# Two layers of cross-attention on one core: a set-up ordered by key chunk, and another placing of projections, splits and divisions among the slots

**Profiler page.** One profiled execution on the slowest core, in us unless ns is written; L12 is line 12 of the kernel. 1 busy time (PEld: TensorE's weight loads), 2 busy tenths in 40 slices (PEclk: granted clock), 3 DMA queues, 4 the chain that ended last, 5 costly groups with the idle time before them and its releaser, 6 DMA issues.

```text
span 1484.6 us, 42586 instructions
## 1 busy us (share of the span) xinstructions
PE 1418.8 (96%) x18048; PEld 1132.1 (76%) x18048; DVE 880.3 (59%) x2292; ACT 588.2 (40%) x1194; POOL 678.1 (46%) x662
## 2 busy tenths in 40 slices
PE   5998999999999999999999999999999999999897
PEld 3777777877887778877888778887788777887775
DVE  5156536686366654667546773567636676457673
ACT  2234423453344433445234443344434443344343
POOL 0325224662356533564345633466334563256575
PEclk9999999999999999999999999999999999999999
DMA  9654432344514553236623466133441445221420
GB/s 348 212 191 174 173 126 84 122 157 149 182 64 150 172 196 126 84 131 216 215 79 115 136 202 237 57 123 128 168 151 64 147 140 197 77 64 58 138 67 28
DMA packets 117289, 209.66 MB, mean 141 GB/s; under 512 B 9724, under 2 KB 90492, under 8 KB 116508
## 3 DMA queue, kind: packets, MB, share of 16 engines
q1 hardware_dynamic: 116988, 206.60, 40.5%
q10 hardware_dynamic: 112, 0.34, 0.1%
HBM read 153.96 MB, written 76.57 MB: 155 GB/s over the span
## 4 chain that ended last, share of the span: by engine, by line
PE 81%; DVE 10%; DMA 4%; issue 3%; ACT 1%; POOL 0%; POOLq 0%; SPq 0%; ACTq 0%; DVEq 0%
PE sc_ps L747 19%; PE job_ps L670 18%; PE job_ps L683 17%; PE pv_ps L768 10%; PE max_ps L707 9%; DVE max_ps L989 5%; PE job_ps L783 4%; PE job_ps L795 2%; PE job_ps L813 2%; DVE recip L1010 2%; DMA max_keys<-mask_rows 1%; DVE xt_lo L976 1%; DMA wk_lo<-weights 1%; DVE chunk_max L989 1%; DMA weights<-in_Wk0T_dram 1%
## 5 line engine op out<-in xcount | busy, mean ns | idle before, releaser
L989 DVE CUSTOM_DVE_ANT_0 max_ps<-max_ps,bias_row 112x500 f32<-112x500 f32 x768 | 507.3, 701 | 302.1 <-PE max_ps L707 301.4
L1212 POOL TENSOR_TENSOR acc<-acc,probs 125x448 f32<-125x448 f32 x384 | 444.9, 1181 | 225.8 <-ACT probs L948 225.8
L948 ACT ACTIVATE probs<-sc_ps 125x448 f32<-125x448 f32 x768 | 380.6, 542 | 412.4 <-PE sc_ps L747 276.8
L1212 POOL TENSOR_TENSOR acc<-probs 125x448 f32<-125x448 f32 x128 | 144.7, 1151 | 374.0 <-ACT probs L948 374.0
L747 PE MATMUL sc_ps<-max_rows,max_keys 64*125 64x224 f32 x1536 | 226.8, 270 | 12.1 <-DVE max_rows L1001 9.4
L768 PE MATMUL pv_ps<-probs,vals 125*32 125x112 f32 x6144 | 206.0, 265 | 0.6 <-ACT probs L948 0.5
L747 PEld LDWEIGHTS sc_ps<-max_rows,max_keys 64*125 64x125 f32 x1536 | 171.3, 186 | 17.8 <-DVE max_rows L1001 10.2
L683 PE MATMUL job_ps<-wv_hi,xt_hi 128*125 128x512 f32 x384 | 159.0, 414 | 9.8 <-ACT vals L900 7.6
L768 PEld LDWEIGHTS pv_ps<-probs,vals 125*32 125x32 f32 x6144 | 139.4, 110 | 32.3 <-issue 1.0
L670 PE MATMUL job_ps<-xt_hi,wk_hi 128*128 128x500 f32 x384 | 156.8, 408 | 3.1 <-DVE xt_lo L976 3.1
L683 PE MATMUL job_ps<-wv_lo,xt_hi 128*125 128x512 f32 x384 | 152.1, 396 | 0.0
(11 more groups left out here) (92 smaller groups left out, 2271.4 us busy)
## 6 DMA issues: line engine op xcount, KB each, us to landing
vals<-in_ctx_dram SPq DMA_DIRECT2D x32, 750.0 KB
context_turned<-in_ctxT_dram SPq DMA_DIRECT2D x7, 3000.0 KB, 18.5
mem_hi<-context_hi SPq DMA_DIRECT2D x28, 750.0 KB, 6.8
xt_lo<-context_turned SPq DMA_DIRECT2D x21, 1000.0 KB, 5.2
context_hi<-xt_hi SPq DMA_DIRECT2D x21, 1000.0 KB, 4.6
context_lo<-xt_lo SPq DMA_DIRECT2D x21, 1000.0 KB, 7.5
mem_lo<-context_lo SPq DMA_DIRECT2D x27, 750.0 KB, 4.4
wo<-in_Wo0T_dram SPq DMA_DIRECT2D x8, 1024.0 KB, 9.7
```

The costliest lines, as they stand in the source:

```text
L948: nc.scalar.activation(tile_of(n).rearrange("p j c -> p (j c)"), sc_ps[n % SC][0:TP, 0:W], ACT.Exp).then_inc(s_exp, 1)
L989: nc.vector.tensor_tensor_reduce(out=bank, in0=bank, in1=bias_row[:, layer, c * CW:(c + 1) * CW], scale=1.0, scalar=FLOOR, op0=ALU.add, op ...
L1212: nc.gpsimd.tensor_tensor(acc[0:TP, h, :], first, probs[0:TP, n % RING * W:(n % RING + 1) * W], ALU.add).then_inc(s_acc, 1)
```

**Old kernel.**

| what | before |
|---|---|
| median of 3 runs | 1489.04 us (1487.1 to 1490.89) |
| the profiled execution | 1486.52 us |
| its span | 1484.6 us |
| TensorE matmuls (PE) | 1418.8 us, 96% |
| VectorE (DVE) | 880.3 us, 59% |
| GpSimd (POOL) | 678.1 us, 46% |
| ScalarE (ACT) | 588.2 us, 40% |

**Task.**

```python
def layer0(x, c):                       # x: 56 x 512, c: 1500 x 512
    Q, K, V = x @ Wq0.T + bq, c @ Wk0.T + bk, c @ Wv0.T + bv
    attn = softmax(heads(Q) @ heads(K).T / 4)      # masked
    x = x + merge(attn @ heads(V)) @ Wo0.T + bo
    return layernorm(x) * ln_g + ln_b

def layer1(x, c):
    Q = (layernorm(x) * gamma + beta) @ Wq1.T
    attn = softmax(heads(Q) @ heads(c).T / 4)
    return x + merge(attn @ heads(c)) @ Wo1.T

out = layer1(layer0(x, c), c)           # for each of the 8 sequences
```

**Modification.**

- The set-up goes by the three key chunks: context chunk, value weights, chunk, key weights, chunk are loaded straight to where they are used, without a copy through DRAM. ScalarE makes the high parts of value weights and context alternately, GpSimd the low part of the value weights, VectorE the rest. The query projection moves from the front to behind the fifth value tile, and its weights and `xT` are loaded later.
- In the steady turn, key projections, value projections and splits are put into other slots; `out` and `add` of layer 1 move one unit later. Strings alone in a slot no longer push out its `weigh`.
- `divide` stands in group 2 rather than 0 of a unit whose first stint is empty, but not in those marked `early`.
- In the last units the layer norm goes over two units.

The core of the diff:

```diff
-OPEN = ["spread", "R", "max", "weigh", "sum", "R", "divide"]
-START = [V(j, 0) for j in range(6)] + [K(0, 0), K(1, 0), K(2, 0)] + [x for j in range(6, J) for x in (V(j, 0), "R")] + [K(3, 0)]
-
-
-def plain(one=(), two=(), three=(), **at):
+OPEN = ["spread", "R", "max", "weigh", "sum", "R"]
+START = [V(j, 0) for j in range(5)] + [("Q", ct) for ct in range(KT)] + [V(5, 0), K(0, 0), K(1, 0), K(2, 0)] + \
+    [x for j in range(6, J) for x in (V(j, 0), "R")] + [K(3, 0)]
+
+
+def plain(one=(), two=(), three=(), early=False, **at):
 
     groups = [list(OPEN)]
     for g in range(1, G):
         stint = {1: one, 3: two, 5: three}.get(g, ())
-        groups.append((list(stint) or ["weigh"]) + ["R"] * (g < G - 1) + list(at.get(f"g{g}", ())))
+        groups.append((list(stint) if any(isinstance(x, tuple) for x in stint) else ["weigh", *stint]) + ["R"] * (g < G - 1) + list(at.get(f"g{g}", ())))
+    groups[0 if one or early else 2].append("divide")
...
             ((0, 1, 0), plain((K(7, 0), K(8, 0)), (), (K(9, 0),))),
-            ((0, 2, 0), plain((K(10, 0), K(11, 0)), g3=("q0",), g4=("split", "split"), g5=("split", "split"))),
-            ((0, 3, 0), [["spread", "max", "weigh", "sum", "divide", "split", "split", K(0, 1)],
-                         ["weigh", "split", "split", V(0, 1), V(1, 1), "R"], ["weigh", "split", "split", "R"],
+            ((0, 2, 0), plain((K(10, 0), K(11, 0)), g3=("split",), g4=("split",))),
+            ((0, 3, 0), [["max", "q0", "split", "split", "weigh", "sum", "divide", "split", "split", K(0, 1)],
+                         ["weigh", "spread", "split", "split", V(0, 1), V(1, 1), "R"], ["weigh", "split", "split", "R"],
...
+    out, add = ((("out", 1, b - 1),), (("add", 1, b - 1),)) if b else ((), ())
     return [((1, 0, b), plain((K(5, c),) if b else (), (), (K(6, c),))),
             ((0, 1, c), plain((K(7, c),), (), (K(8, c),))),
-            ((1, 1, b), plain((K(9, c),), (), (K(10, c),))),
-            ((0, 2, c), plain((), (K(11, c),), (), g4=("split",), g5=("split",))),
-            ((1, 2, b), plain((), (("out", 1, b - 1),) if b else (), (), g3=(("add", 1, b - 1),) if b else (), g4=("split",))),
-            ((0, 3, c), plain((), (V(0, d), V(1, d)), (K(0, d),), g1=("split", "q0"), g2=("split",), g3=("split",), g4=("split",))),
-            ((1, 3, b), plain(("split", V(2, d), "split", K(1, d), "split", "split", ("out", 0, c)), (V(3, d), K(2, d), V(4, d)),
-                              ("z", V(5, d), "Q1", V(6, d)), g1=("split", ("add", 0, c), LN[0]), g2=(LN[1],), g3=(LN[2],))),
-            ((0, 0, d), plain((V(7, d), V(8, d)), (V(9, d), V(10, d)), (V(11, d), K(3, d), K(4, d))))]
+            ((1, 1, b), plain((K(9, c),))),
+            ((0, 2, c), plain(("split", K(10, c)))),
+            ((1, 2, b), plain(("split", "split", K(11, c)))),
+            ((0, 3, c), plain((), (*out, "split"), (*add, V(0, d), "split", "q0", V(1, d), K(0, d)))),
+            ((1, 3, b), plain((V(2, d), "split", "split", V(3, d), "split", K(1, d), ("out", 0, c)), (V(4, d), "split", "split", V(5, d), K(2, d)),
+                              ("z", V(6, d), "Q1", V(7, d)), g1=("split", ("add", 0, c), LN[0]), g2=("split", LN[1]), g3=(LN[2],))),
+            ((0, 0, d), plain((V(8, d),), (V(9, d), V(10, d)), (V(11, d), K(3, d), K(4, d))))]
...
-            ((0, 3, c), plain((), (("out", 1, b - 1),), g3=(("add", 1, b - 1),))),
-            ((1, 1, b), plain((), (("out", 0, c),), g3=(("add", 0, c), LN[0]), g4=(LN[1],), g5=(LN[2],))),
-            ((1, 2, b), plain((), ("z",), ("Q1",))),
-            ((1, 3, b), plain()),
-            ((1, 0, c), plain((), (("out", 1, b),), g3=(("add", 1, b),))), ((1, 1, c), plain()), ((1, 2, c), plain()),
+            ((0, 3, c), plain((), (("out", 1, b - 1),), early=True, g3=(("add", 1, b - 1),))),
+            ((1, 1, b), plain((), (("out", 0, c),), early=True, g3=(("add", 0, c),), g4=(LN[0],))),
+            ((1, 2, b), [[*OPEN, "divide"], ["weigh", "R", LN[1]], ["weigh", "R"], ["weigh", "R", LN[2]], ["weigh", "z", "R"], ["Q1"]]),
+            ((1, 3, b), plain(early=True)),
+            ((1, 0, c), plain((), (("out", 1, b),), early=True, g3=(("add", 1, b),))), ((1, 1, c), plain(early=True)), ((1, 2, c), plain(early=True)),
...
             by_rows = lambda w: w.rearrange("(k p) n -> p k n", p=P)
-            sp.dma_start(raw_wq0, by_rows(Wq0T)).then_inc(s_q0w, 16)
-            sp.dma_start(xT_sb, by_rows(xT)).then_inc(s_q0w, 16)
-            sp.dma_start(w_dram[0], Wv0T).then_inc(s_wcopy, 16)
+            for c in range(NC):
+                sp.dma_start(e_raw[:, c, :, :], by_rows(ctxT[0, :, c * CW:(c + 1) * CW])).then_inc(s_xt[c], 16)
+                if c == 0:
+                    sp.dma_start(wo[:, :, :], by_rows(Wv0T)).then_inc(s_wv, 16)
+                elif c == 1:
+                    sp.dma_start(raw_wk, by_rows(Wk0T)).then_inc(s_wk, 16)
             for src, dst in ((mask0T, mask_rows[0]), (mask1T, mask_rows[1])):
                 sp.dma_start(dst, src).then_inc(s_maskin, 16)
             for dst, src in ((bq_raw[:, :], bq), (cols[:, 1, :], bk), (cols[:, 2, :], bv), (cols[:, 3, :], gamma),
                              (cols[:, 4, :], beta), (ident_sb, ident), (hmask[:, :], headmask), (hsel[:, :], halves)):
                 sp.dma_start(dst, src).then_inc(s_consts, 16)
-            for k in range(KT):
-                sp.dma_start(e_raw[:, k, :], ctxT[0, k * P:(k + 1) * P, :]).then_inc(s_first[k], 16)
-                if k == 1:
-                    sp.wait_ge(s_wcopy, 16)
-                    sp.dma_start(wv_lo[:, :, :].bitcast(F32), by_rows(w_dram[0])).then_inc(s_wv, 16)
-                    sp.dma_start(w_dram[1], Wk0T).then_inc(s_wcopy, 16)
-            sp.dma_start(ctx_dram[1], ctxT[1]).then_inc(s_ctx, 16)
-            sp.wait_ge(s_wcopy, 32)
-            sp.dma_start(wk_lo[:, :, :].bitcast(F32), by_rows(w_dram[1])).then_inc(s_wk, 16)
+            sp.wait_ge(s_wv_lo, KT)
+            sp.dma_start(wo[:, :, :], by_rows(Wq0T)).then_inc(s_wq, 16)
+            sp.wait_ge(s_wk_lo, 1)
+            sp.dma_start(xT_sb, by_rows(xT)).then_inc(s_xT, 16)
...
+            def queries0(key):
+                _, ct = key
+                if ct == 0:
+                    pe.wait_ge(s_wq, 16)
+                    pe.wait_ge(s_xT, 16)
+                bank = take_bank(key)
+                for k in range(KT):
+                    mm = pe.matmul(bank[:, 0:B * S], wo[:, k, ct * P:(ct + 1) * P], xT_sb[:, k, :], start=k == 0, stop=k == KT - 1)
                 mm.then_inc(s_job, 1)
...
             def split_hi(b, n):
                 k, t = piece(n)
                 if n % KT == 0:
-                    act.wait_ge(s_xt[n // KT], 16 * b)
-                nc.scalar.activation(xt_hi[:, k, t], xt_lo[:, k, t].bitcast(F32), ACT.Copy).then_inc(s_split_hi, 1)
+                    act.wait_ge(s_xt[n // KT], 16 * (b + 1))
+                src = xt_lo[:, k, t].bitcast(F32) if b else e_raw[:, n // KT, k, :]
+                nc.scalar.activation(xt_hi[:, k, t], src, ACT.Copy).then_inc(s_split_hi, 1)
 
             def value_tile(key):
                 _, j, b = key
                 act.wait_ge(s_job, banks.done(key))
+                if b == 0:
+                    act.wait_ge(s_split_lo, KT * min(((j + 1) * H - 1) // (KT * CW) + 1, NC))
...
-            act.wait_ge(s_bq, 1)
-            act.wait_ge(s_consts, CONSTS)
-            for k in range(KT):
-                act.wait_ge(s_job, banks.done(("Q", k)))
-                nc.scalar.activation(q0_all[:, k, :], job_ps[banks.slot(("Q", k))][:, 0:B * S], ACT.Identity,
-                                     bias=cols[:, 0, k:k + 1], scale=SCALE).then_inc(s_free_act, 1)
-
-                act.wait_ge(s_first[k], 16)
-                for n in range(PARTS):
-                    t = slice(n * PT, (n + 1) * PT)
-                    nc.scalar.activation(xt_hi[:, k, t], e_raw[:, k, t], ACT.Copy).then_inc(s_split_hi, 1)
+            act.wait_ge(s_wv, 16)
+            for n in range(PIECES):
+                if n < KT:
+                    nc.scalar.activation(wv_hi[:, n, :], wo[:, n, :], ACT.Copy).then_inc(s_wv_hi, 1)
+                elif n == 2 * KT:
+                    value_tile(START[0])
+                split_hi(0, n)
             act.wait_ge(s_wk, 16)
-            nc.scalar.activation(wk_hi[:, :, :], wk_lo[:, :, :].bitcast(F32), ACT.Copy).then_inc(s_wk_hi, 1)
-            for x in START:
+            nc.scalar.activation(wk_hi[:, :, :], raw_wk, ACT.Copy).then_inc(s_wk_hi, 1)
+            for x in START[1:]:
+                if x == ("Q", 0):
+                    act.wait_ge(s_bq, 1)
+                    act.wait_ge(s_consts, CONSTS)
                 if x[0] == "V":
                     value_tile(x)
                 elif x[0] == "K":
                     key_hi_part(x)
+                elif x[0] == "Q":
+                    act.wait_ge(s_job, banks.done(x))
```

(135 more changed lines are left out.)

**After the run.** The edit cost 1.0% of the run time.

The changed kernel takes 1503.1 us (median of 4 runs, 1498.82 to 1509.55), the kernel before 1488.07 us beside it. The ratio is 1.0103, 95% interval [1.0063, 1.0144]: the change makes the kernel slower by about 15 us, where 1483 us had been forecast. The profiled execution of the changed kernel took 1498.82 us (span 1496.9 us), that of before 1486.52 us (span 1484.6 us). That of the changed kernel is the fastest of its four; their granted clocks were 0.986, 0.982, 0.978 and 0.982, that of before 0.990.

What follows compares the result with a forecast made beforehand. TensorE was taken to bound the kernel nearly everywhere. From 1489 us, 4 us at the start and 2 us in the tail came off, the middle summing to 0 (-13 + 9 + 4): 1483 us, 8 in 10 between 1471 and 1492.

Steps and rivals of the forecast that it cites:

- Start: Set-up: first value tile starts at about 15 us, queries add about 12 us to the stream; some 4 us won.
- Waits for VectorE in the middle: Steady turns: projections in all slots and later division win back 13 us of the 9.4 and 9.3 us waits.
- The wait ahead of the second key projection, K(1): Steady turns: last split stands behind V(3); TensorE waits about 2 us, 12 us in 6 turns, where 3.1 were lost.
- The wait of the first round of maxima behind the third key projection, K(2): Steady turns: K(2) directly ahead of a round of maxima costs an estimated 0.7 us a turn, 4 us.
- The failed step: Middle sum: new waits of 12 us before K(1), net +9, and 4 us at K(2), against -13, giving 0.
- Last units: Tail: 2 us won, because the norm no longer comes in one unit.
- The strongest way to a slower kernel: New waits in full (+13 us), half the VectorE waits gone (-6.5), start even: 1495 us; slower by over 0.3%: 0.13.

**Why the prediction was wrong.**

The forecast was 1483 us, made of 4 us won at the start, nothing in the middle and 2 us won in the last units. Measured were 1503.1 us against 1488.07 us. Between the two profiled executions the start won 4.5 us, the middle lost 7.7 us and the last units lost 9.1 us.

The main cause of the slowdown is where splits and norm stand in VectorE's order of work. With four split tokens of each turn moved to earlier slots and nothing else the kernel took 1481.2 us instead of 1503.1, and with the norm of the last units also put back into one unit 1470.2 us. The two placings cost 33 us, and hide a gain of 19 us that the rest of the change has over the kernel before.

- *Start: right.* It was said that the queries leave the shadow of the loads, that the first value tile starts at 15 us and that 4 us are won. It started at 16.5 us, the queries took 12.3 us, and unit 0 began 4.5 us earlier.
- *Waits for VectorE in the middle: right.* 13 us were to come back; waits for row maxima and for rounds of maxima fell from 9.4 and 9.3 to 1.6 and 2.4 us, 14.7 us together. Both reasons given had their part, the new lists of the turn and the later division. With the turn of before put back, the wait for row maxima was 7.8 us again; with the early division put back too, the wait for rounds of maxima rose from 5.6 to 13.5 us over the whole run.
- *The wait ahead of the second key projection, K(1), behind the split that stands after the value tile V(3): right as far as it went.* Forecast about 2 us a turn, measured 1.91 us. The wait of the first round of maxima behind the third key projection, K(2), was forecast at 4 us in all and measured at 4.6 us.
- *The failed step: the new waits were summed to 12 + 4 us, with K(2) taken as free of waits for its splits.* Its last two splits stand in VectorE's order behind the maxima, the residual and most of the norm. VectorE stood idle for 5.4 us before that, waiting for the maxima behind K(1), and then worked from 526.1 to 537.4 us almost without a pause; TensorE waited 2.31 us, which is 13.9 us in six turns that the sum did not hold. Both waits in six turns and 1.6 us in the first units make the 27.0 us that the trace has for key projections, where 3.1 us had been and 12 us were forecast. The step counted the chain of one split and not the order of VectorE. Moving the four tokens brought the 27.0 us down to 0.5 us; 10 us came back as waits ahead of rounds of maxima.
- *The clock was left out of the sum.* Where TensorE had idled ahead of K(1) and K(2), matmuls in some turns then ran at a lower granted clock (0.66 in a window of 5 us that holds such a K(1), at 340 to 345 us). One turn with these drops took 180.7 us at a mean of 0.98, its neighbours 177.5 to 177.8 us at 1.00. The kernel before has such turns too, 178.6 and 179.6 us at 0.99 beside 176.2 to 176.8 us at 1.00, so the drops alone are not new. Over whole runs the changed kernel had clocks of 0.978 to 0.986, with early splits 0.985 to 0.988. That the medians differ by 21.9 us through the early splits, the profiled executions by only 15.8 us, goes with this: profiled were the fastest of the four runs of the changed kernel and the slowest of the four with early splits. At a clock of 1.00 the early splits save 2.6 us a turn, some 16 us in six turns; that the rest of the 21.9 us is clock is an estimate and was not measured apart.
- *Last units: the other way.* A norm over two units was said to win 2 us. The stretch from the last key projections to the end grew by 9.1 us, and with the norm alone put back the kernel took 1491.0 us. Spread out, the norm is done at 1406.1 us, TensorE waits 3.3 us for it, and the 32 matmuls of the layer-1 queries then take 7.00 instead of 3.51 us at a granted clock of 0.50. The forecast had no term for the length of the norm's last instruction, which took 3.89 us beside additions of GpSimd where it takes 0.53 us in a turn; at 0.53 us it would have been done before TensorE came to wait for it.
- *The strongest way to a slower kernel* was put at 1495 us, from the two waits and a start that breaks even. It named the right kind of wait, held it for less than half as large (12 us of 27.0), and had no term for the last units.

With the turn of before put back whole, its early division included, the kernel took 1492.0 us, and with that turn but with the late division 1503.9 us: value projections then waited 20.2 us for a PSUM bank that the division frees. So what the late division saves ahead of rounds of maxima is lost where splits stand ahead of it on VectorE and a projection needs its bank.

**What to carry to other kernels.**

When tokens are moved among slots, follow each engine's own list in its order, not the chain of one token: a producer of 0.7 us cost TensorE 2.3 us here, standing behind a norm on the same engine and behind a wait of that engine for TensorE. Put what feeds TensorE (here the splits) a slot or more ahead of its use, in a unit where the producing engine has gaps, and keep what must free a PSUM bank ahead of work that can wait. A change with several parts can hide its gain: here two placings cost 33 us and the rest won 19, which only moving single tokens showed.

**What the hardware showed that was not expected.**

The normalising instruction (56 x 512 elements) took 3.89 us in the last units and 0.53 us at its median, while GpSimd ran five additions in a row:

```profile
1400.32 5.47 POOL L1217 TENSOR_TENSOR acc<-acc,probs 125x448 f32<-125x448 f32 x5
...
1402.19 3.89 DVE L1101 TENSOR_SCALAR norm<-resid,mv,rstd 56x512 f32<-56x512 f32 x1
```

It ended at 1406.08 us, right behind the last of them at 1405.79 us. In a turn, where it began ahead of an addition, the norm kept its 0.53 us and the addition took 1.33 us instead of 1.12 us:

```profile
543.57 0.53 DVE L1101 TENSOR_SCALAR norm<-resid,mv,rstd 56x512 f32<-56x512 f32 x1
543.77 1.33 POOL L1217 TENSOR_TENSOR acc<-acc,probs 125x448 f32<-125x448 f32 x1 [3.77 <-ACT probs L953]
```

The other traces repeat this. The last norm took 3.89 to 3.90 us in the four kernels that spread it over two units, and 1.92 to 1.93 us in the three that keep it in one, where fewer additions ran beside it. Of the 84 splits behind the set-up of the changed kernel, the 41 with no GpSimd instruction beside them took 0.67 to 0.68 us, and all 29 that took over 0.8 us, up to 1.92 us, had one beside them for more than half of their time. No run moved GpSimd's additions alone, so that one engine stood in the way of the other is argued from these rows. The Trainium skill ("SBUF — State Buffer", section "Who interferes with whom") states that VectorE in a two-port mode and GpSimd take a shared pair of ports as a whole, so that the later of the two blocks; the trace agrees with a block of that kind, 3.89 for 0.53 us, but the norm waited for three more additions behind the one that was running when it began.

The granted clock differs from run to run with the same instructions. The stretch from unit 0 to the first layer-1 queries, whose lists are the same in both, took 121.9 us at a mean clock of 1.00 in the changed kernel, 122.0 us at 1.00 with the norm put back, and 125.7 us at 0.96 in the profiles of both kernels with early splits; whether that is chance, one profile of each does not tell. Runs of the kernel with the norm put back went from 1480.2 us at 0.996 to 1497.8 us at 0.984. A single profiled execution of this kernel can mislead by several us.
